# Expert blocks of a four-layer network: unrolled instruction streams of three engines turned into hardware loops

## What was changed

The stages of the expert blocks on ACT and DVE become loops over the pairs (six turns of six blocks; the last three blocks stay written out), and the one on PE a loop of twelve turns of three blocks, the last three written out. Inside a loop the block number is in a register, so that semaphore values, table positions, DRAM addresses and gate columns are worked out from it. On PE the expert of a block is no longer handed on from the block before; each block loads its own (`e0`) and the next one's (`e1`) from the table.

```diff
@@ -1100,7 +1100,7 @@
             gate(moe_pair(0), 1)
-            for pair in range(NBLK // 6):
+            with act.Fori(0, NBLK // 6) as pair:
                 nxt = next_expert(pair * 6, False)
                 packed = [packed_of(pair * 6 + i, False) for i in range(3)]
                 for h in range(2):
@@ -1927,7 +1927,7 @@
             clamp(moe_pair(0), 1)
-            for pair in range(NBLK // 6):
+            with dve.Fori(0, NBLK // 6) as pair:
                 nxt = next_expert(pair * 6, False)
                 for h in range(2):
                     for q in range(3):
@@ -2417,18 +2417,16 @@
-            def expert_of(j):
-                return pe.value_load(tab[0:1, 0, j:j + 1], min_val=0, max_val=E - 1)
-
-            def block_pe(it, q, e0, last):
+            def block_pe(it, q, last):
                 j = it * 3 + q
+                e0 = pe.value_load(tab[0:1, 0, j:j + 1] if last else tab[0:1, 0, bass.ds(j, 1)], min_val=0, max_val=E - 1)
                 pe.wait_ge(bu_split, j + 1 if last and q == 2 else j + 2)
                 pe.wait_ge(y_ready, j + 1)
                 for kc in range(KC):
                     mm = transposed(TP[:, kc * P:(kc + 1) * P], m_y[:, kc * P:(kc + 1) * P])
                 mm.then_inc(ty_done, 1)
                 if not (last and q == 2):
-                    e1 = expert_of(j + 1)
+                    e1 = pe.value_load(tab[0:1, 0, j + 1:j + 2] if last else tab[0:1, 0, bass.ds(j + 1, 1)], min_val=0, max_val=E - 1)
                     up_glu(j + 1, (q + 1) % 3, e1, e1 % 2)
                     up_lin(j + 1, (q + 1) % 3, e1, e1 % 2)
@@ -2437,7 +2435,6 @@
                 product(DN[:], by_hi, by_lo, e0 % 2, 2 * M_PIECE).then_inc(dn_done, 1)
-                return None if last and q == 2 else e1
@@ -2446,10 +2443,11 @@
-            e0 = expert_of(0)
-            for it in range(NBLK // 3):
+            with pe.Fori(0, NBLK // 3 - 1) as it:
                 for q in range(3):
-                    e0 = block_pe(it, q, e0, it == NBLK // 3 - 1)
+                    block_pe(it, q, False)
+            for q in range(3):
+                block_pe(NBLK // 3 - 1, q, True)
```

## The program it belongs to

```python
x = hidden_states.reshape(-1, H)
logits = x @ gate_w.T + gate_b
top_vals, top_idx = jax.lax.top_k(logits, TOP_K)
routing = jax.nn.softmax(top_vals.astype(jnp.float32), axis=-1).astype(x.dtype)
out = jnp.zeros_like(x)
for e in range(E):
    h = x @ w1[e].T + b1[e]
    x_glu = h[:, 0::2]
    x_lin = h[:, 1::2]
    y = x_glu * jax.nn.sigmoid(1.702 * x_glu) * (x_lin + 1.0)
    ye = y @ w2[e].T + b2[e]
    we = jnp.sum(routing * (top_idx == e), axis=-1)
    out = out + ye * we[:, None]
```

## The kernel as it stood

| | |
|---|---|
| time, median of 3 | 2526.01 us (2520.18 to 2530.62) |
| time of the profiled execution | 2520.18 us |
| its span | 2518.4 us |
| mean granted TensorE clock | 0.974 of full speed |
| PE busy | 2231.3 us, 89%, 10427 matmuls |
| PEld busy | 1646.0 us, 65% |
| DVE busy | 1861.7 us, 74% |
| ACT busy | 1001.7 us, 40% |
| POOL busy | 679.7 us, 27% |
| instruction queues | 38 + 86 packets, 0.62 + 0.70 MB |

### Profiler output for the unedited kernel

The page is one execution under the profiler, slowest core; times in us unless marked ns, Lnnn a source line. Parts: engine busy times, 40 slices in busy tenths (PEclk is TensorE's granted clock), DMA queues, the critical chain, the costliest instruction groups (busy, mean ns, idle before and its releaser), DMA issues.

```text
span 2518.4 us, 33213 instructions
## 1 busy us (share of the span) xinstructions
PE 2231.3 (89%) x10427; PEld 1646.0 (65%) x10427; DVE 1861.7 (74%) x2830; ACT 1001.7 (40%) x2075; POOL 679.7 (27%) x544
## 2 busy tenths in 40 slices
PE   0789989989897899789879999999999988999998
PEld 0344444444445778677668888878888876788886
DVE  8989898998978765676545667778777785666665
ACT  3243342442342444555334444444444444222222
POOL 5434434334331533444411012122112210000000
PEclk9999999999999899999989999999999998999999
DMA  5001001001023532452331010010010101000001
GB/s 210 17 26 42 34 17 50 17 17 50 17 100 143 184 131 81 163 194 89 128 118 34 1 34 25 8 43 17 17 38 29 43 17 51 26 25 25 25 12 67
DMA packets 52812, 148.83 MB, mean 59 GB/s; under 512 B 5008, under 2 KB 5008, under 8 KB 48336
## 3 DMA queue, kind: packets, MB, share of 16 engines
q1 hardware_dynamic: 34144, 96.08, 10.8%
q10 hardware_dynamic: 12864, 32.81, 3.5%
q0 software_dynamic: 5680, 18.62, 2.5%
HBM read 113.14 MB, written 34.34 MB: 59 GB/s over the span
## 4 chain that ended last, share of the span: by engine, by line
PE 34%; issue 32%; POOL 11%; DVE 9%; POOLq 7%; ACT 3%; DMA 2%; ACTq 1%; DVEq 0%; another core or an unknown queue 0%; SPq 0%
PE bank L342 9%; PE bank L344 9%; PE bank L343 9%; POOLq L497 2%; PE bank L2347 2%; POOL g_v L505 2%; POOL g_v L498 2%; POOLq L520 1%; POOLq L523 1%; POOL g_s L519 1%; POOLq L509 1%; DVE rinv L1983 1%; PE bank L2398 1%; PE bank L2400 1%; POOL g_v L521 1%
## 5 line engine op out<-in xcount | busy, mean ns | idle before, releaser
L2222 PE MATMUL bank<-um,w_in 128*128 128x512 f32 x576 | 264.2, 613 | 5.6 <-DVE lm L1566 5.4
L2222 PEld LDWEIGHTS bank<-um,w_in 128*128 128x128 f32 x576 | 110.4, 197 | 137.0 <-issue 128.9
L342 PE MATMUL bank<-u_hi,aw_hi 128*128 (+1 forms) x384 | 158.3, 412 | 12.9 <-DVE u_lo L1963 9.1
L1186 ACT ACTIVATE probs<-bank,nmx 128x128 f32<-128x128 f32 (+3 forms) x256 | 131.6, 527 | 93.5 <-DVE nmx L1986 93.5
L1193 ACT ACTIVATE pt_hi<-bank 128x512 fp32r<-128x512 f32 (+1 forms) x192 | 94.0, 526 | 163.1 <-PE bank L2347 162.7
L344 PE MATMUL bank<-u_hi,aw_lo 128*128 (+1 forms) x384 | 151.9, 395 | 0.0
L343 PE MATMUL bank<-u_lo,aw_hi 128*128 (+1 forms) x384 | 151.5, 395 | 0.0
L452 DVE TENSOR_TENSOR_SCAN g_s<-decay,g_s 128x512 f32<-128x512 f32 x96 | 133.5, 1432 | 7.9 <-POOL g_v L498 7.9
L2398 PE MATMUL bank<-mw,bu_hi 128*128 (+1 forms) x312 | 127.9, 410 | 12.7 <-DVE mw L1850 7.3
L2001 DVE TENSOR_TENSOR pt_lo<-bank,pt_hi 128x512 fp32r<-128x512 f32 (+1 forms) x192 | 108.7, 593 | 39.1 <-ACT pt_hi L1193 37.6
L344 PE MATMUL bank<-u_hi,fw_lo 128*128 128x512 f32 x352 | 137.0, 389 | 0.0
(11 more groups left out here) (384 smaller groups left out, 6167.2 us busy)
## 6 DMA issues: line engine op xcount, KB each, us to landing
m_stage<-in_moe SPq DMA_DIRECT2D x21, 1024.0 KB, 6.7
y_slot<-m_o ACTq DMA_DIRECT2D x39, 256.0 KB
g_v<-in_fT SPq DMA_DIRECT2D x18, 512.0 KB, 3.6
gates<-g_v SPq DMA_DIRECT2D x18, 512.0 KB, 2.8
f_stage<-in_ffn SPq DMA_DIRECT2D x11, 768.0 KB, 4.2
u_g<-gates SPq DMA_DIRECT2D x8, 1024.0 KB, 10.7
aw_in<-in_att SPq DMA_DIRECT2D x4, 1280.0 KB
w_in<-in_w_in ACTq DMA_DIRECT2D x1, 4640.0 KB, 16.7
```

The source lines that it names most:

```text
L342: nc.tensor.matmul(out, hi_w, hi_x, start=start, stop=False)
L1186: A(probs[:, h % 2, PR_AT[qb]:PR_AT[qb] + w], S_[bk][:, c0:c0 + w], ACT.Exp, bias=nmx[:, h % 2, qb:qb + 1], scale=SCALE, accum_out=rsum[:, ...
L2222: mm = M(dst[:], w_in[:, k, c0:c0 + P], um[:, k, :], start=(k == 0), stop=(k == KC - 1))
```

## On the chip

Slower: a run takes 1.3% more time than it did.

| | before | after |
|---|---|---|
| time, median | 2525.44 us (2520.18 to 2530.62, 4 runs) | 2553.05 us (2547.46 to 2554.62, 4 runs) |
| span of the profiled execution | 2518.4 us | 2545.6 us |
| mean granted TensorE clock | 0.974 | 0.963 |

The change made the kernel slower: ratio 1.0126, 95% interval 1.0085 to 1.0168, or 27.6 us between the medians. Executions of one kernel spread: 21 of the changed kernel lie between 2547.29 and 2574.2 us, with a median of 2554.46 us.

The account below looks back on a forecast made before the run. The prediction took the expert stage to be bounded by TensorE (PE). ScalarE's returns 19 us, less 3 us slack, plus 3 us register work, gave 19 us more, so 2545 us, range 2529 to 2575 us.

Parts of the forecast that it names:

- Direction and chain: Expert stage: slower (chance 0.68), as ScalarE's late returns at group starts reach TensorE through the latency chain TensorE, ScalarE, VectorE, TensorE.
- The price of a return: ScalarE's loop at the starts of groups of six blocks: five returns at 3.8 us each, 19 us in all.
- Three microseconds of it in slack: At ScalarE's group starts: about 3 of the 19 us vanish, since not each start now stalls TensorE fully.
- TensorE's and VectorE's returns hidden: Expert stage loops: TensorE's returns hide behind queued matmuls; VectorE's five, 2 us each, run parallel to ScalarE's; nothing added.
- Register arithmetic, 3 us as an estimate: Semaphore values and addresses worked out on three engines, expert number loaded twice on TensorE: mostly done ahead, 3 us added.

## Looking back

### Why the prediction was right, and which step of its sum was missing

**Cause.** The kernel lost 27.6 us because ScalarE's new loop returns five times at the one place of a turn where ScalarE is already late: a turn handles six blocks and ends at the start of the next group of six. Behind the loop's branch ScalarE stood still for 2.70 us and again for 1.23 us at the return at 959 us; its idle time at a group start rose from 3.5 to 4.3 us to 7.9 to 10.5 us, 23.5 us over five. The high part of the down product's input (by_hi, made by ScalarE) came that much later, the low part by_lo of VectorE behind it, and TensorE's idle time at the five starts went from 5.0 to 27.2 us. With ScalarE's loop alone in the kernel before, it took 2551.37 us against 2525.89; with the other two loops and ScalarE written out, 2529.86; with two of ScalarE's five returns left, 2545.74; with ScalarE's return moved behind its copy bu_hi, where it waits for TensorE anyway, 2533.9.

**Direction and chain: right.** The forecast was slower, 2545 us in 2529 to 2575, through ScalarE's returns at group starts; measured 2553.05, slower by 1.3%, with the whole interval of the ratio (1.0085 to 1.0168) above 1.

**The price of a return: right.** It was read from ScalarE's attention loop in the same kernel (3.74 and 3.84 us) as 5 x 3.8 = 19 us. The two gaps at one return add to 3.93 us, and the idle time before the group's first instruction grew by 4.1 to 4.5 us at four returns and by 6.1 us at the fourth in order, register work of about 0.7 us included. Less that work, the five add to some 20 us.

**Three microseconds of it in slack: too hopeful.** Of 23.5 us of new lateness 22.2 reached TensorE. Two of the five starts had no TensorE idle time before, and still each passed on over 4 us (4.08 of 4.13 and 4.20 of 4.52 us). There ScalarE's lateness had used up nearly all of the cover that the up products give, so an addition went straight through.

**The missing term: the clock.** The sum (19 us for returns, 3 off for slack, 3 for register work) held no price for what idle time does to TensorE behind it. After an idle time of 4.08 us the granted clock was 0.50, the lower level of 1.2 GHz, for some 3.5 us, and matmuls of 512 columns started 0.43 us apart instead of 0.23. It was 0.50 behind all five of the lengthened idle times. In windows of 1 us it adds up to some 55 us at 0.50 in the stage after and 20 before; with ScalarE's loop alone it is 55 too, with ScalarE written out 31, and with its return moved 27. The length of an idle time alone does not settle it: the kernel before kept to 0.23 us behind 3.62 us, but fell to 0.50 behind 2.92 and 1.87 us early in the stage. The waits of TensorE between its first transpose of tokens and its last of m_y add to 40.4 us before and 58.6 us after, 18.2 more, while that stretch grew by 29.3 us (814.8 to 1223.3 us before, 814.24 to 1252.1 after). The other 11 us are slower matmuls: TensorE's busy time in the stage rose from 371.9 to 382.9 us for nearly as many matmuls (1716 and 1714), and its mean granted clock fell from 0.98 to 0.94. The Trainium skill ("TensorE: Matmul & The Clock Gate", Part 1: The HAM clock gate) calls the throttled clock the default that activity releases; the trace agrees, with 0.50 behind each of the five lengthened idle times. By size this term covers the difference between 19 us forecast and 27.6 measured. That the 19 us come so near the 18.2 us of added waits is in part luck: the group starts alone brought 22.2 us, and the stage's other waits shrank by 4.0 us, which the forecast did not have.

**TensorE's and VectorE's returns hidden: right.** The instruction queue that moved 19 packets in the stage before moved 2 after, and TensorE shows no wait at its own returns: its turn of three blocks was hardly fetched again. With the loops of VectorE and TensorE alone TensorE waited 21.2 us for by_lo, against 20.6 before. The other queue rose from 26 to 31 packets. It moved 19 without ScalarE's loop and 38 with ScalarE's loop alone, so ScalarE's loop adds 12 in either company. One packet moved within ScalarE's first gap (at 960.6 us), none within the second (the nearest, at 962.7, came 0.4 us ahead of it). That the first gap is a fetch is inferred from this; what the second is stays open, and no run changed the fetch alone. The Trainium skill ("Runtime: NRT & Kernel Launch", Instruction fetch mechanics) states that a taken branch whose target is outside the two pages held makes the engine wait for a fetch, and gives TensorE four times the room of most other engines; ScalarE's first gap and TensorE's silent queue fit this. VectorE's return lies inside its own wait for ScalarE's by_hi or weight copy, which at those starts lasted 7.2 us or more.

**Register arithmetic, 3 us as an estimate: not settled.** At a group start without a return ScalarE's idle time is 0.7 us longer than with written-out code. The kernel with ScalarE's return moved was still slower by 8.0 us between the medians (ratio 1.0039, interval 1.0024 to 1.0055), the one without ScalarE's loop by 4.0 us, with an interval that includes 1 (0.9984 to 1.0059). In their profiled executions the stage from the first transpose of tokens to the last of m_y took 411.7 and 411.9 us against 408.5, so only 3.2 and 3.4 us more. That is near the estimate, but it is one execution each, and why the rest of the kernel was longer too, though the change leaves it alone, stays open.

### What to carry to other kernels

Price a hardware loop by the engine and the place of its returns, not by their number alone: take from the trace what a return costs on that engine (3.7 to 4 us on ScalarE in most places here) and look whether the engine is late or waiting where the turn ends. If it must loop, cut the loop where it waits for another engine: with five returns at the group start the kernel lost 27.6 us, with five behind bu_hi, one stop shorter each, 8 us, the register work included in both. And where a delay leaves TensorE idle for some us, add what its lower clock takes from the matmuls behind it: here 11 us on top of 18. Nor is that addition a fixed sum: the kernel before passed an idle time of 3.62 us without it.

### What the runs showed of the hardware beside this

A return of ScalarE's loop at the group start has two stops, not one: 2.70 and 1.23 us at 959 us, 2.78 and 1.15 us at 899 us. With the return moved behind bu_hi the second is missing. At the fourth return, with DMA 43% busy in the 50 us around it (1086 to 1136 us) against 24% around the second (935 to 985 us), the first stop was 5.10 us and the second 1.33. That the traffic made it longer is only a guess. TensorE's twelve turns left no idle time that the profile puts down to their returns, while ScalarE paid about 4 us or more for each of five.
